# Two stacked graph layers on one core: edges sorted on the chip, dense work split in two streams

**Profile.** How to read it: one execution, slowest core, us unless ns; L and a number is a source line. 1 busy time by engine, 2 the same in 40 slices (tenths; PEclk the granted TensorE clock), 3 DMA queues, 4 the chain that set the end, 5 groups by cost and what they waited for, 6 DMA issues and landing times.

```text
span 3606.2 us, 81464 instructions
## 1 busy us (share of the span) xinstructions
PE 2866.8 (79%) x18579; PEld 2260.9 (63%) x18579; DVE 2789.1 (77%) x12277; ACT 2180.6 (60%) x6813; POOL 2879.6 (80%) x2367
## 2 busy tenths in 40 slices
PE   4888888888877777778778888988898886666664
PEld 4888888888755555555556666766676665333332
DVE  4877777777778999998978888888888886556565
ACT  2333333333267777777768888887888786444443
POOL 4888888888678888888877888888888886677776
PEclk9999999999989999998989999999999998777777
DMA  6555555555523333333334444544454453122221
GB/s 186 171 160 169 162 166 164 164 167 162 146 62 73 73 73 73 73 73 73 73 70 124 122 120 127 127 122 119 127 128 118 123 127 89 55 69 69 74 70 55
DMA packets 345967, 405.55 MB, mean 112 GB/s; under 512 B 83328, under 2 KB 223258, under 8 KB 345924
## 3 DMA queue, kind: packets, MB, share of 16 engines
q1 hardware_dynamic: 217348, 304.48, 25.4%
q0 software_dynamic: 128576, 100.60, 18.0%
HBM read 169.10 MB, written 238.24 MB: 113 GB/s over the span
## 4 chain that ended last, share of the span: by engine, by line
POOL 30%; issue 29%; DVE 14%; PE 13%; DMA 8%; ACT 4%; POOLq 1%; DVEq 1%; ACTq 0%; SPq 0%
POOL streams L496 12%; DVE streams L1241 6%; POOL agg L499 5%; PE bank L688 5%; POOL streams L575 4%; DMA xs<-in_x,idx 4%; POOL count L499 3%; POOL out L621 2%; PE bank L650 2%; DMA agg<-put,pidx 2%; PE bank L765 2%; DVE d_st L1419 2%; PE bank L777 2%; ACT d_junk L1046 1%; POOL xs L496 1%
## 5 line engine op out<-in xcount | busy, mean ns | idle before, releaser
L688 PE MATMUL bank<-w_rel,streams 128*128 128x128 f32 x6272 | 719.5, 276 | 0.0
L499 POOL DMA_INDIRECT agg<-put,pidx x392 | 627.4, 1600 | 109.0 <-issue 90.0
L688 PEld LDWEIGHTS bank<-w_rel,streams 128*128 128x128 f32 x6272 | 711.5, 193 | 0.0
L1241 DVE SCALAR_TENSOR_TENSOR streams<-cols 128x256 f32<-128x256 f32 x1568 | 544.4, 419 | 190.8 <-PE bank L688 171.7
L650 PE MATMUL bank<-ident,streams 128*128 128x128 f32 (+1 forms) x2752 | 455.1, 293 | 210.6 <-DVE streams L1526 87.3
L650 PEld LDWEIGHTS bank<-ident,streams 128*128 128x128 f32 (+1 forms) x2752 | 309.1, 146 | 392.9 <-DVE streams L1526 165.8
L496 POOL DMA_INDIRECT streams<-agg,idx x392 | 398.0, 1015 | 121.5 <-issue 118.4
L765 PE MATMUL bank<-dx1T,u 128*128 128x512 f32 x490 | 334.5, 770 | 200.7 <-ACT dx1T L928 192.3
L966 ACT ACTIVATE same<-dq,one 128x256 bf16<-128x256 f32 x196 | 98.0, 500 | 557.3 <-DMA count<-cnt_new,put_cnt 557.3
L1070 ACT ACTIVATE streams<-streams,d_small 128x128 f32<-128x128 f32 x980 | 402.4, 482 | 38.4 <-DVE d_small L1444 32.5
L499 POOL DMA_INDIRECT count<-cnt_new,put_cnt x196 | 327.6, 1672 | 69.2 <-issue 32.0
(11 more groups left out here) (134 smaller groups left out, 6392.5 us busy)
## 6 DMA issues: line engine op xcount, KB each, us to landing
agg<-zeros SPq DMA_DIRECT2D x394, 256.0 KB
streams<-in_x SPq DMA_DIRECT2D x196, 256.0 KB, 3.4
out<-streams SPq DMA_DIRECT2D x196, 256.0 KB
xs_kept<-xs SPq DMA_DIRECT2D x98, 128.0 KB
xd_kept<-xd SPq DMA_DIRECT2D x98, 128.0 KB, 1.7
streams<-xs_kept SPq DMA_DIRECT2D x98, 128.0 KB, 3.5
streams<-xd_kept SPq DMA_DIRECT2D x98, 128.0 KB, 3.6
y_all<-in_edge_attr SPq DMA_DIRECT2D x98, 128.0 KB, 3.3
```

What stands on the lines that cost most here:

```text
L499: pool.indirect_dma_start(table, bass.IndirectOffsetOnAxis(at, 0), src, None, compute_op=ALU.add).then_inc(s, 16)
L688: mm = pe.matmul(y_ps[b.slot][:, j * D:j * D + D], masked[b.slot][:, r, j * P:j * P + P], w_rel[:, r, :], start=(r == 0), stop=(r == R - 1))
L1241: ins = stt(out=masked[b.slot][:, r, :], in0=cols[b.slot][:, 0:2 * P], scalar=float(r), in1=cols[b.slot][:, 2 * P:4 * P], op0=ALU.is_equal ...
```

**Starting point.**

| what | value |
|---|---|
| time, median of 3 (lowest, highest) | 3611.33 us (3604.55, 3617.08) |
| span of the profiled execution | 3606.2 us |
| PE busy | 2866.8 us (79%) |
| PE weight load busy | 2260.9 us (63%) |
| DVE busy | 2789.1 us (77%) |
| ACT busy | 2180.6 us (60%) |
| POOL busy | 2879.6 us (80%) |
| instructions | 81464 |
| bytes moved | 405.55 MB in 345967 packets |

**Reference program.**

```python
# x: 100000 x 128 f32; 25000 edges (src, dst) with dst sorted; 16 edge types
def L0(x, src, dst, edge_type, W_rel, W_root, bias):
    seg = dst * 16 + edge_type
    cnt = segment_sum(ones(E), seg, N * 16)
    agg = segment_sum(x[src], seg, N * 16) / maximum(cnt, 1)[:, None]
    out = einsum('nri,rio->no', agg.reshape(N, 16, 128), W_rel)
    return relu(out + x @ W_root + bias)

def L1(x, src, dst, edge_attr, ...):
    h = relu(concatenate([x[src], x[dst], edge_attr], -1) @ msg_W1 + msg_b1)
    aggregated = segment_sum(h @ msg_W2 + msg_b2, dst, N)
    u = relu(concatenate([x, aggregated], -1) @ upd_W1 + upd_b1)
    return layer_norm(x + u @ upd_W2 + upd_b2) * gamma + beta   # normalized, then scaled and shifted

x1 = layernorm(x + L0(x, ...))
result = layernorm(x1 + L1(x1, ...))
```

**Modification.** Nearly the whole kernel is written anew, and unrolled. The pieces are:

- The tables agg0, agg1 and count are gone. The edges are put in the order of their type on the chip, by a bitonic sort on DVE (120 exchange steps over 256 words in each of 128 partitions, with 16 turns by PE transposes). Rows of x[src] are gathered in this order in 53 groups of 512, and each tile of 128 rows is multiplied with the one matrix of its type, loaded by a register (stream T). Two more sorts (stream S) and scans over runs of equal dst (stream R) run beside it.
- Stream B (49 groups of 512 edges) gathers the products back in the order of dst, with x[dst], sums them over equal dst by an equality mask, and carries the sum of a run from tile to tile in SBUF. The x1 rows of the edges' dst stay in SBUF.
- POOL then puts them into x1_table (196 scatters). Stream C gathers x1[src] and edge_attr, and forms message, sum (again carried from tile to tile) and update, in the reverse order; it starts after the last put. Its results stay in SBUF, and POOL scatters them at the end (196 scatters), once the dense output is stored.
- The dense pass is two streams of 196 groups with three steps of drain each: L0 (x to x1_table) and L1 (x1_table to out). All engines follow one static list, PLAN. By it no L0 step comes before T, 85 L0 steps run beside T, 114 beside B, 20 of L1 beside B, 72 of L1 between B and C, and 107 beside C.

```diff
+    PER = EP // P
+    LAST_PER = E - (P - 1) * PER
+    assert 0 < LAST_PER <= PER
...
+    YROW = D + 2
+    LATE = 26
+    COPIED = 96
...
+    SORT_STEPS = 7 + 2 * 8
+    L0_STEPS, L1_STEPS = NG + 3, NG + 3
+    due = 0.0
+    for n in range(NT + 1):
+        add("T")
+        if n < SORT_STEPS:
+            add("S")
+        for stage, when in enumerate((25, 29, 33, 37)):
+            if n == when:
+                PLAN.append(("R", stage))
+        due += 1.0 if n < SORT_STEPS else 2.0
+        while due >= 1 and at["L0"] < L0_STEPS:
+            add("L0")
+            due -= 1
+    due0 = due1 = 0.0
+    rate0 = (L0_STEPS - at["L0"]) / (NB + 1.0)
+    for n in range(NB + 3):
+        due0 += rate0
+        due1 += 0.4
+        PLAN.append(("B", n))
+        while due0 >= 1 and at["L0"] < L0_STEPS:
+            add("L0")
+            due0 -= 1
+        if n > 2 and due1 >= 1:
+            add("L1")
+            due1 -= 1
+    add("L0", L0_STEPS - at["L0"])
+    while at["L1"] < COPIED - 4:
+        add("L1")
+    rate1 = (L1_STEPS - at["L1"]) / (NB + 4.0)
+    due1 = 0.0
+    for n in range(NB + 4):
+        PLAN.append(("C", n))
+        due1 += rate1
+        while due1 >= 1 and at["L1"] < L1_STEPS:
+            add("L1")
+            due1 -= 1
+    add("L1", L1_STEPS - at["L1"])
+    dense_use, used = {}, 0
+    for stream, n in PLAN:
...
-            def add_rows(table, at, src, s):
+            def put(table, at, src, s):
                 pool.indirect_dma_start(table, bass.IndirectOffsetOnAxis(at, 0), src, None,
-                                        compute_op=ALU.add).then_inc(s, 16)
...
-            def add_counts(b):
-                if not b.within(0, NB):
-                    return
-                pool.wait_ge(a_put, b.n + 1)
-                pool.wait_ge(a_cnt, b.n + 1)
-                after(pool, a_counted, b.n * 32)
-                apart(pool)
-                for j in range(2):
-                    add_rows(count, put_cnt[b.slot][:, j:j + 1], cnt_new[b.slot][:, j:j + 1], a_counted)
-            def phase1(b):
...
-                after(pool, d_r, g.n)
-                pool.tensor_tensor(dx1b[:, :, :], dx1[g.slot], beta[:, :].unsqueeze(1).to_broadcast([P, 4, D]),
-                                   ALU.add).then_inc(d_x1b, 1)
...
+            pool.wait_ge(r_dve, READY)
             for s in range(2):
-                pool.wait_ge(d_stored[s], 16 * (NG // 2))
-            each(pool, NQ + 3, 6, 3, phase4)
-            pool.wait_ge(q_out, 64 * NQ)
+                pool.wait_ge(t_kept[s], 16 * len(range(s, NT, 2)))
+            pool.wait_ge(t_late, 16)
+            for b in range(NB):
+                after(pool, b_val, b - BY + 1)
+                after(pool, b_s, b - BX + 1)
+                after(pool, b_xT_ps, b - BX + 1)
+                for j in range(4):
+                    t = 4 * b + j
+                    gather(by[b % BY][:, j, :], y_table, yrow_i[:, t:t + 1], b_y[b % BY])
+                for j in range(4):
+                    t = 4 * b + j
+                    gather(bx[b % BX][:, j, :], A["x"], xd_i[:, t:t + 1], b_x[b % BX])
+            for s in range(L0O):
+                pool.wait_ge(z_kept[s], 16 * len(range(s, NG, L0O)))
+            for b in range(NB):
+                pool.wait_ge(b_x1, b + 1)
+                for j in range(4):
+                    t = 4 * b + j
+                    put(x1_table, put_x1_i[:, t:t + 1], rows_all[:, t, :], x1_put)
+            pool.wait_ge(x1_put, 16 * TILES)
+            for i in range(NB):
+                after(pool, c_xT_ps, i - 1)
+                after(pool, c_aT_ps, i - 1)
+                for j in range(3, -1, -1):
+                    t = 4 * group_of(i) + j
+                    gather(cx[i % 2][:, j, :], x1_table, src_i[:, t:t + 1], c_x[i % 2])
+                for j in range(3, -1, -1):
+                    t = 4 * group_of(i) + j
+                    gather(ca[i % 2][:, j, :], A["edge_attr_128"], id_i[:, t:t + 1], c_a[i % 2])
+            for s in range(L1O):
+                pool.wait_ge(u_kept[s], 16 * len(range(s, NG, L1O)))
+            for i in range(NB):
+                pool.wait_ge(c_o, i + 1)
+                for j in range(3, -1, -1):
+                    t = 4 * group_of(i) + j
+                    put(out, put_out_i[:, t:t + 1], rows_all[:, t, :], out_put)
+            pool.wait_ge(out_put, 16 * TILES)
         @block.tensor
...
+            def type_step(n):
+                m = n - 1
+                if 0 <= m < NT:
+                    pe.wait_ge(t_xT, m + 1)
+                    pe.wait_ge(t_w[m % 2], 64 * turn(m, 2))
+                    after(pe, t_y, m)
+                    for j in range(4):
+                        ins = mm(tY_ps[:, j * D:(j + 1) * D], txT[m % 2][:, j * P:(j + 1) * P], tw[m % 2][:, j, :],
+                                 start=(j == 0), stop=True, skip_group_check=True)
+                    ins.then_inc(t_y_ps, 1)
+                if n < NT:
+                    pe.wait_ge(t_x[n % TX], 64 * turn(n, TX))
+                    after(pe, t_xT, n)
+                    for j in range(4):
+                        ins = tr(tT_ps[:, j * P:(j + 1) * P], tx[n % TX][:, j, :], ident[:, :])
+                    ins.then_inc(t_xT_ps, 1)
...
+            def l1_step(n):
+                m = n - 1
+                if n < NG:
+                    pe.wait_ge(u_x[n % L1X], 16 * turn(n, L1X))
+                    after(pe, d_T, dense_use["L1", n])
+                    for t in range(4):
+                        ins = tr(dT_ps[:, t * P:(t + 1) * P], ux[n % L1X][:, t, :], ident[:, :])
+                    ins.then_inc(d_T_ps, 1)
+                if 0 <= m < NG:
+                    pe.wait_ge(u_uT, m + 1)
+                    after(pe, u_t, m)
+                    for t in range(4):
+                        mm(dV_ps[:, t * D:(t + 1) * D], uuT[:, t * P:(t + 1) * P], u2c[:, :],
+                           start=(t == 0), stop=False, skip_group_check=True)
+                    mm(dV_ps[:, :], ones3[:, :], bias_rows(2), start=False, stop=True, skip_group_check=True).then_inc(u_v_ps, 1)
+                if n < NG:
+                    pe.wait_ge(d_T, dense_use["L1", n] + 1)
+                    after(pe, u_uT, n)
+                    mm(dU_ps[:, :], u1a[:, :], uxT, start=True, stop=True).then_inc(u_u_ps, 1)
...
-            def by_type(b, j):
-                if not b.within(0, NB):
-                    return
-                after(pe, a_y, b.n - 1)
-                for r in range(R):
-                    if j == 0 and r % 4 == 0:
-                        pe.wait_ge(a_masked, (b.n * (R // 4)) + r // 4 + 1)
-                    mm = pe.matmul(y_ps[b.slot][:, j * D:j * D + D], masked[b.slot][:, r, j * P:j * P + P],
-                                   w_rel[:, r, :], start=(r == 0), stop=(r == R - 1))
-                if j == 1:
-                    mm.then_inc(a_y_ps, 1)
-            def phase1(b):
...
+            def c_step(i):
+                f, g, v = i - 1, i - 2, i - 3
+                do_f, do_g, do_v = 0 <= f < NB, 0 <= g < NB, 0 <= v < NB
+                def f_cross(j):
+                    if not do_f:
+                        return
+                    k = 4 * f + 3 - j
+                    after(pe, c_f, k)
+                    last = cf[f % 4][0:32, j + 1, :] if j < 3 else cf[(f - 1) % 4][0:32, 0, :]
+                    mm(cF_ps[:, j * D:(j + 1) * D], ccross[f % 3][0:32, j, :], last,
+                       start=False, stop=True, skip_group_check=True).then_inc(c_f_ps, 1)
...
+                if do_v:
+                    act.wait_ge(c_t, v + 1)
+                    for j in range(4):
+                        ins = act.activation(junk[:, j, :], ct[0][:, j, :], ACT.Square, accum_out=ss2[1][v % 2][:, j:j + 1])
+                    ins.then_inc(c_sq, 1)
+                    act.wait_ge(c_sq, v + 1)
+                    root(sd2[1][v % 2][:, :], ss2[1][v % 2][:, :]).then_inc(c_root2, 1)
...
+            def l1_step(n):
+                if n < NG:
+                    act.wait_ge(d_T_ps, dense_use["L1", n] + 1)
+                    after(act, u_u_ps, n)
+                    copy(uxT, dT_ps[:, :]).then_inc(d_T, 1)
+                m = n - 3
+                if 0 <= m < NG:
+                    act.wait_ge(u_scaled3, m + 1)
+                    if m >= L1O:
+                        act.wait_ge(u_kept[m % L1O], 16 * (m // L1O))
+                    shift_scale(uo[m % L1O], ur[m % 2], nm3[0][m % 2], rs3[0][m % 2]).then_inc(u_o, 1)
+                if n < NG:
+                    act.wait_ge(u_u_ps, n + 1)
+                    after(act, u_v_ps, n)
+                    act.activation(uuT, dU_ps[:, :], ACT.Relu, bias=u1_b[:, 0:1]).then_inc(u_uT, 1)
+                m = n - 1
+                if 0 <= m < NG:
+                    act.wait_ge(u_t, m + 1)
+                    for t in range(4):
+                        ins = act.activation(junk[:, t, :], ut[:, t, :], ACT.Square, accum_out=ss2[0][m % 2][:, t:t + 1])
```

(221 more changed lines are left out.)

2161 lines of the change are left out of this document (1000 added, 1161 removed).

**Predicted.** The prediction took serial stages on the critical path to bound the kernel; its six terms summed to 3215 us, about 400 us under the time before. It predicted 3200 us, between 2930 and 3480 us 8 times in 10.

**Effect.** Run time went up by 6.5%.

The change makes the kernel slower: 3845.23 us (median of 4, 3835.34 to 3848.45) against 3607.94 us before (median of 4, 3592.41 to 3617.08). The ratio is 1.0653 with a 95% interval of 1.0623 to 1.0683.

The account below looks back on a forecast made before the run.

Parts of the forecast that it names:

- head: preparation, first sort: Start of the kernel: 120 exchanges of two dependent DVE operations of about 0.25 us, and 16 turns, 145 us.
- stream T, two sorts, 85 L0 steps: Stream T beside two sorts and 85 L0 steps: ACT and DVE both near 340 us, so 400 us.
- stream B, 114 L0 and 20 L1 steps: Stream B beside dense steps: ACT and PE about 12 us in each of 52 steps, 700 us with waits.
- 72 L1 steps alone: Between B and C: ACT 5.7 us a step, 7 us with DVE's products waiting for the squares, 500 us.
- stream C, 107 L1 steps: Stream C: ACT and PE both near 21 us a step, 23 us with the tile-to-tile carries, 1220 us.
- final scatters alone: End of the kernel: 196 scatters alone, each 0.98 us busy and 0.3 us idle, 250 us.
- ACT and PE about 12 us in each of 52 steps, 700 us with waits: Stream B's term in the sum: each step costs ACT and PE about 12 us, 700 us in all with waits.
- half-speed clock: PE's clock in the thin stages, as in stage 4 before; counted only in the slower end near 3680 us.
- thin stages: Stages said to risk a half-speed PE clock, as in stage 4 before, with every engine below 480 of 656 us busy.
- slower case: Streams B and C: carries and fixed order stretch steps to 17 and 28 us, at half-speed clock; near 3680 us.
- the work removed: Edge work: most of the masked products and POOL's 588 adding scatters of about 1.6 us go away.

**Why the prediction was wrong.**

The forecast was 3200 us, 11% faster; the kernel took 3845.23 us, 6.5% slower than 3607.94 us. The main cause is the granted clock of TensorE in stream B, the stage that gathers the products in the order of dst and carries sums from tile to tile. The clock there was 0.58 with PE busy 83% of 1102 us. With the four carry matmuls of a step spread over all 128 rows of the array, the added rows being zero, the clock rose to 0.91, stream B took 848 us and the kernel 3593.99 us. These 251 us are more than the whole 237 us by which the change made the kernel slower. They are not the whole miss of the forecast: without the low clock in B the kernel is level with the one before (3593.99 us against 3603.89 us on the same chip, one run each), and not 11% faster.

The forecast was a sum of six stages. Term by term:

| stage | forecast | measured | what the runs showed |
|---|---|---|---|
| head: preparation, first sort | 145 us | 154 us | right |
| stream T, two sorts, 85 L0 steps | 400 us | 522 us | 469 us when the weights are loaded only twice |
| stream B, 114 L0 and 20 L1 steps | 700 us | 1102 us | 848 us at clock 0.91; 697 us without carries |
| 72 L1 steps alone | 500 us | 440 us | DVE does wait for what ACT makes of the squares (136 us in all), but a step took 6.1 us and not 7 |
| stream C, 107 L1 steps | 1220 us | 1361 us | 1297 us with its carries on all rows |
| final scatters alone | 250 us | 263 us | right |

**The step that failed is "ACT and PE about 12 us in each of 52 steps, 700 us with waits" for stream B.** Its cost of PE holds only near the full clock, and it names no clock for the new mix of work: at a clock of 0.91 PE was busy 11.2 us a step (582.76 us over 52), at the 0.58 that was granted 17.5 us (910.51 us over 52), and it bounded the stage alone. Of the 402 us that this term missed, 254 us went away with the rows of the carries (1102 to 848 us). Another 151 us went with the carries themselves (848 to 697 us): their matmuls, and PE's waits for ACT's copy behind each. The forecast had left only about 1.5 us a step for all waits. That B without any carries took 697 us does not confirm the forecast's 700 us, which was meant for a stage with them.

**The half-speed clock was in the forecast, but tied to the wrong sign.** It expected the lower level in thin stages, where PE has little to do. It gave it only to its slower case, in which the carries' rounds from engine to engine stretch B's steps to 17 us and C's to 28 us, for 3680 us in all. Stage 4 before was thin, with a clock of 0.77 and PE busy 63%. Stream B was not thin: PE was busy 83% of it, as much as in stream C, whose clock was 0.87. With its four carries a step on 128 rows instead of 32, B's clock was 0.91, and no share of busy time shows that. Narrow carries are not enough to explain it, though: stream C runs 784 of its 5988 PE instructions on 32 rows, 13%, against 392 of 3360, 12%, in B, and held 0.87. C's sit on the first 32 rows of the array and B's on the last, and the rest of the mix differs too; which of these makes B fall so far wasn't tried. B's real step, 1102 us over 52, was 21.2 us, worse than the 17 us of the slower case. At a clock of 0.91 it was 16.3 us, and there the reason of that case, the carries' rounds, does hold with the 151 us above.

**The forecast of stream C was 141 us short.** It had ACT and PE both near 21 us a step. PE's busy time was 21.2 us (1125.48 us over 53 steps), 83% of the stage, so PE did bound it, but ACT needed only 16 us. With its eight carries a step on all 128 rows it took 1297 us, so about half of the miss goes with the narrow carries; the clock itself rose only from 0.87 to 0.89. The rest, 77 us, wasn't taken apart; in the trace of this stage PE waits 112 us for DVE's sum before L1's second product.

**Stream T was 122 us short,** as the forecast counted engines and not transfers. It had ACT and DVE near 340 us, and they were busy 261 and 281 us. Dense rows are stored twice there (x1_table and x1_copy), beside weights for each tile, and the DMA engines were busy 76%. Loading the weights only twice gave back 53 us; the rest stays open.

**What held:** the work removed was real. DVE's busy time fell by 923 us and POOL's by 1468 us. It bought little, since after the change PE sets the pace of B and C, and PE's busy time fell by only 169 us, part of it spent at the lower clock. The head and the final scatters, 417 us with no dense work beside them, are the fixed price of sorting first and scattering last, and were forecast within 22 us.

The Trainium skill ("TensorE: Matmul & The Clock Gate", section "What's actually happening") says that the throttled state is the default and that activity releases it. This case's trace agrees only in part: streams B and C both had PE busy 83% of the time and were granted 0.58 and 0.87, so the share of busy time does not decide by itself. The same page's section on the PE-mode transpose says that transposes don't count as busy in the same way. Stream B has many of them (916 of its 3360 PE instructions, lines L793, L803, L839 and L848), and with the wide carries it held 0.91 with every one of them in place, so they alone don't hold the clock down; what share they have in the 0.58 is open.

**What to carry to other kernels.**

When PE is the engine that will bound a stage, its cost has to be taken at a clock that the stage's own mix can hold; look at the granted clock of a window beside its busy share, for a busy share of 83% at 0.58 is a stage that could run in much less. Matmuls that use few rows of the array, as the carries here, are cheap in count and may cost the clock of everything around them; where operands can be padded with zeros for nothing, try it. What it gave differs by stage: 254 us in stream B and 64 us in C, which has more of them. The bias matmuls on three rows weren't tried. A rewrite that takes work from DVE and POOL gains only what the next engine lets through.

**What the runs showed of the hardware.**

- The rows that a matmul uses can change the granted clock, at equal instruction counts. With the four carries of a step (8 of about 65 PE instructions) going from the last 32 rows to all 128, stream B's clock went from 0.58 to 0.91. The rows added held zeros, so it isn't their values that count. Without the carries it was 0.90.
- The share of narrow matmuls doesn't set the clock by itself: stream C held 0.87 with 13% of its PE instructions on 32 rows, and stream B 0.58 with 12%.
- The wide matmul itself is no dearer: at or near the full clock a carry of two instructions took 0.39 us on 128 rows in stream B, and 0.38 to 0.48 us on 32 rows in stream C.
- Adding PE work can shorten a stage that PE bounds: 605 more instructions in stream B took it from 1102 to 975 us, at a clock of 0.81 instead of 0.58 and a busy share of 82% instead of 83%.
- The same work holds its clock only roughly. Stream B with wide carries ran at 0.91 and 848 us in one kernel, and at 0.85 and 869 us in another in which only stream C differed, on another chip. Four executions of that second kernel had mean clocks from 0.818 to 0.832 and took 3528.99 to 3549.14 us, the fastest of them at the highest clock.
